# Eight retrieval heads of the second tile in two groups of four, with new engine orders

### Which function is being tuned?

```python
x = x + L0_attn(layernorm(x))            # differential causal attention, 8 heads
x = x + L0_ffn(layernorm(x))             # silu(gate) * up, hidden 1024
x = x + L1_attn(layernorm(x))            # the retrieval: below
x = x + L1_ffn(layernorm(x))             # weights looked up: lut[idx], hidden 688

def entmax15(x):
    x = (x - jnp.max(x, -1, keepdims=True)) / 2.0
    ...                                  # sort, cumulative sums: the threshold tau_star
    return jnp.square(jnp.clip(x - tau_star, 0.0, None))

def L1_attn(hidden):                     # 8 heads of 128, 256 memory rows
    Q = layernorm(hidden, g_state, b_state) @ Wq.T
    mn = layernorm(memory, g_mem, b_mem)
    K, V = heads_of(mn @ Wk.T), heads_of(mn @ Wv.T)
    xi = heads_of(Q)
    for _ in range(3):
        scores = jnp.einsum('bhsd,hnd->bhsn', xi, K) * beta
        w = entmax15(scores)
        xi = jnp.einsum('bhsn,hnd->bhsd', w, V)
    return merge(xi) @ Wo.T
```

### What was edited?

The second tile's heads form two groups (streams `r10`, `r11`), each with thresholds, semaphores and two banks of its own; its output product gets bank 4. The first tile's eight heads stay one group (`r00`). The lists of bank uses belong to the group. All four order strings are new. The methods of `Retrieval` loop over the pairs and quads of their own group.

```diff
--- before.py
+++ after.py
@@ -40,8 +40,8 @@
 EVALS = 4
 TOP = 8
 
-HEAD_GROUPS = ((range(0, RH),),) * QT
-ACT_HEADS = (0, 8, 8, 8, 6)
+HEAD_GROUPS = ((range(0, RH),), (range(0, RH // 2), range(RH // 2, RH)))
+ACT_HEADS = {RH: (0, 8, 8, 8, 6), RH // 2: (0, 4, 4, 4, 3)}
 
 
 
@@ -52,7 +52,8 @@
 
 
 TILE_BANKS = ((5, 6, 7), (4, 0, 1, 2, 3))
-RETRIEVAL_BANKS = ((5, 6, 7), (0, 1, 2, 3))
+RETRIEVAL_BANKS = (((5, 6, 7),), ((0, 1), (2, 3)))
+OUT_BANK = (None, 4)
 
 
 class Memory:
@@ -904,7 +905,8 @@
     def __init__(self, nc, mem, g, ps, t, before):
         self.g, self.ps, self.t, self.before = g, ps, t, before
         name = f"r{t}"
-        self.groups, self.uses = [], []
+        self.groups = []
+        self.out_bank = OUT_BANK[t]
         self.xi = mem.take(f"{name}_xi", [P, RH, P])
         self.norm_x = mem.take(f"{name}_norm_x", [P, C])
         self.hid_T = mem.take(f"{name}_hid_T", [P, KC, P])
@@ -949,22 +951,26 @@
             act.activation(self.hid_T[:, kc, :], self.ps[:, TILE_BANKS[self.t][0], kc * P:(kc + 1) * P], ACT.Identity,
                            scale=self.g.state_gb[:, 0, kc:kc + 1], bias=self.g.state_gb[:, 1, kc:kc + 1]).then_inc(self.hid_ready, 1)
 
+    def bank_out(self):
+        return self.groups[0].bank("out") if self.out_bank is None else self.out_bank
+
     def pe_out(self, pe, quad):
 
-        group, = self.groups
-        pe.wait_ge(group.xi_ready, STEPS * group.QUADS + quad + 1)
-        if quad == 0:
+        n = quad if len(self.groups) > 1 else 0
+        group = self.groups[n]
+        pe.wait_ge(group.xi_ready, STEPS * group.QUADS + quad - n + 1)
+        if quad == 0 and self.out_bank is None:
             group.await_bank(pe, "out")
         for h in range(4 * quad, 4 * quad + 4):
-            last = pe.matmul(self.ps[:, group.bank("out"), 0:C], self.xi[:, h, :], self.g.r_wo[:, h, :],
+            last = pe.matmul(self.ps[:, self.bank_out(), 0:C], self.xi[:, h, :], self.g.r_wo[:, h, :],
                              start=h == 0, stop=h == RH - 1)
         if quad == RH // 4 - 1:
             last.then_inc(self.out_full, 1)
 
     def dve_out(self, dve):
-        X, (group,) = self.g.X[:, self.t, :], self.groups
+        X = self.g.X[:, self.t, :]
         dve.wait_ge(self.out_full, 1)
-        dve.tensor_tensor(X, X, self.ps[:, group.bank("out"), 0:C], ALU.add).then_inc(self.added, 1)
+        dve.tensor_tensor(X, X, self.ps[:, self.bank_out(), 0:C], ALU.add).then_inc(self.added, 1)
 
 
 class Retrieval:
@@ -976,8 +982,9 @@
 
     def __init__(self, nc, mem, g, ps, ends, n):
         self.g, self.ps, self.ends, self.t = g, ps, ends, ends.t
-        self.n, self.heads, self.banks = n, HEAD_GROUPS[ends.t][n], RETRIEVAL_BANKS[ends.t]
+        self.n, self.heads, self.banks = n, HEAD_GROUPS[ends.t][n], RETRIEVAL_BANKS[ends.t][n]
         ends.groups.append(self)
+        self.uses = []
         H = self.H = len(self.heads)
         self.PAIRS, self.QUADS = H // 2, H // 4
         name = f"r{ends.t}{n}"
@@ -1000,26 +1007,25 @@
         self.turn_full, self.turn_taken = sem("turn_full"), sem("turn_taken")
 
     def bank(self, *use):
-        return self.banks[self.ends.uses.index((self.n, *use)) % len(self.banks)]
+        return self.banks[self.uses.index(use) % len(self.banks)]
 
     def await_bank(self, pe, *use):
 
-        at = self.ends.uses.index((self.n, *use)) - len(self.banks)
+        at = self.uses.index(use) - len(self.banks)
         if at < 0:
             return
-        n, kind, *rest = self.ends.uses[at]
-        user = self.ends.groups[n]
+        kind, *rest = self.uses[at]
         if kind == "queries":
-            pe.wait_ge(user.xi_ready, rest[0] + 1)
+            pe.wait_ge(self.xi_ready, rest[0] + 1)
         elif kind == "retrieved":
-            pe.wait_ge(user.xi_ready, user.QUADS * (rest[0] + 1) + rest[1] + 1)
+            pe.wait_ge(self.xi_ready, self.QUADS * (rest[0] + 1) + rest[1] + 1)
         elif kind == "scores":
-            pe.wait_ge(user.base_ready, rest[0] * user.H + 2 * rest[1] + 2)
+            pe.wait_ge(self.base_ready, rest[0] * self.H + 2 * rest[1] + 2)
         else:
-            pe.wait_ge(user.turn_taken, rest[0] * user.PAIRS + rest[1] + 1)
+            pe.wait_ge(self.turn_taken, rest[0] * self.PAIRS + rest[1] + 1)
 
     def act_heads(self, k):
-        return ACT_HEADS[k]
+        return ACT_HEADS[self.H][k]
 
     def await_relu(self, engine, s, k, h):
 
@@ -1191,20 +1197,24 @@
 
 INTERLEAVED = {
     "pe":
-        "a*32 x0 a*2 x0*2 a*8 x0*4 a*3 x0 a*2 x0 a*3 x0 a*3 r0 a r0 a r0*2 a r0*2 x1*10 r1*5 r0*3 r1 r0*7 r1*10 r0*10 "
-        "r1*10 r0*6 x0*2 r1*6 x0 x1*2 x0*5 x1 x0 x1*6",
+        "a*33 x0 a*5 x0*2 a*3 x0*6 a*5 x0 a*5 r00 a*3 r00 a*2 r00*3 x1 r00 x1*9 r10 r11 r10*2 r11*2 r00*10 r10*2 r11*2 r10 r11 "
+        "r10*2 r11*2 r00*10 r10*3 r11*2 r10*2 r11*3 r00*6 x0 r10*2 x0 r11*2 r10 r11 x0 x1*2 x0*4 x1 x0 x1 x0 x1*5",
     "act":
-        "a*5 l*2 a*3 l*2 a*6 l a*2 l*2 a l a*4 x0 l*4 a*4 x0*2 l*4 x0 a x0 a*3 l a l*3 a x0 a*2 r0 a l*2 r0*3 x1 r0*2 x1 "
-        "r0*2 x1 r0*2 x1*2 l*2 r0*4 x1 r0*4 r1*2 r0*5 r1 r0 r1 r0 r1*2 r0*2 r1*2 r0 r1*2 r0*3 r1*4 r0*4 r1*4 r0*4 r1*5 "
-        "r0*2 r1*2 r0*2 r1 l*2 r1 r0*3 r1*4 r0*4 r1*4 r0*2 r1*4 r0 l*2 r1*4 r0*3 r1*4 r0 r1 r0 r1*2 r0*2 r1*2 r0 r1*4 "
-        "r0*3 r1*4 r0*4 r1*4 r0*4 r1 r0 r1 r0*2 r1*2 r0*2 r1*9 x0*4 x1*4",
+        "a*5 l a*3 l*3 a*8 l*2 a l*2 a*5 x0 l*4 a*3 x0*3 l*3 x0 l a*4 x0 a l*4 a*4 r00*3 x1 r00*3 x1*2 r00 x1 r00*3 x1 l*3 "
+        "r00*4 l x1 r00*4 r10 r11 r00*2 r10*2 r00 r11*2 r00*4 r10*2 r00 r11*2 r00 r10 r00 r10 r00 r11 r00*2 r11 r00*4 r10*2 "
+        "r11*2 r00*3 r10 r00 r10*2 r11*2 r10 r00*2 r11*2 r00*2 r10 r11 r00*2 r10*2 r00 r11*2 r00*3 r10*2 r00 r11*2 r00*2 r10*2 "
+        "r11*2 l r00 r10*2 l*2 r11*2 l r10*2 r00 r10*2 r00*2 r11*2 r10 r11*2 r00*4 r11 r10*2 r11*2 r00*4 r10*2 r11*2 r00*4 "
+        "r10*2 r11*2 r00*5 r10*2 r00*2 r11*2 r00*2 r10*3 r11*2 r10 r11*2 r10 r11 x0*4 x1*4",
     "dve":
-        "l*4 a l*4 a*2 x0 l x0 l*7 x0 a x0 l*2 x0 l*2 x0*4 l*3 a l r0*2 a x1 r0 x1 r0*7 x1 r0*3 x1*3 r0*3 x1*2 r0*2 x1 "
-        "r0*4 l r0*6 l r0 r1*2 l r1*8 r0*2 r1 r0 r1*2 r0 r1*3 r0*6 r1*6 r0*6 r1*6 r0*6 r1 l r0*6 r1 r0 r1*15 r0*2 r1*6 "
-        "r0*3 r1*6 r0*5 r1 l*2 r0*6 r1*10 r0*6 r1*6 r0*6 r1*6 r0 r1*7 x0*2 l x0 x1 x0 x1*2 x0*3 x1*4",
+        "l*4 a l*3 a l a x0 l x0 l*5 x0 l*2 x0 a x0*2 l x0*2 l x0 l*4 a l*2 a x1 r00*2 x1 r00*8 x1*3 r00*4 x1 r00*2 x1*2 r00*2 "
+        "x1 r00*4 l r00*6 r10*2 r11*2 r10*2 r00 r10 r11*2 r10 r11 l r11 r10*4 r11*2 r00*2 r11 r00 r11 r10*2 r00*7 r10 r11*2 r10 "
+        "r11 r00 r11 r00*3 r10 r00*2 r10*2 r11 r10 r11 r00 r11*2 r00 r10 r00*4 r11 l*2 r00*6 r10*2 r11*2 r10*3 r11 r10 r11 r00 "
+        "r11*2 r10*4 r11*4 r00 r10*3 r00 r10 r11*3 r00 r11 r10*3 r00 r10 r11*2 r00 r11 r10 r11 l r00*3 r11 r00*2 l r10 r00*2 "
+        "r10 r00*2 r10 r11*2 r00*2 r10 r11*2 r10 r11 r10 r00 r11 r00*3 r10 r00*2 r10*2 r11 r10 r11*2 r00 r11 r00*5 r10*4 r11*3 "
+        "r00 r11 r10*4 l r11*4 r10 r11 x0*4 x1*3 x0*3 x1*4",
     "pool":
-        "l*8 x0 l*12 x0 x1 l*3 r0*4 l x1 r0*4 r1*4 r0*2 r1*2 r0*2 r1*2 r0*4 r1*4 l*4 r1*4 r0*4 r1*2 r0*2 r1*2 r0*2 r1*4 "
-        "x0 x1",
+        "l*8 x0 l*8 x0 l*4 x1 l*4 r00*4 x1 r00*4 r10*2 r11*2 r10*2 r11*2 r00*2 r10*2 r11*2 r00*2 r10*2 r11*2 r00*4 l*4 r10*2 "
+        "r11*2 r10*2 r11*2 r10*2 r11*2 r10*2 r11*2 r00*4 r10*2 r11*2 r00*2 r10*2 r11*2 r00*2 r10*2 r11*2 r10*2 r11*2 x0 x1",
 }
 
 
@@ -1262,8 +1272,9 @@
     yield "dve", ("out", t)
 
 
-def retrieval_parts(t):
-    at, pairs, quads = (t, 0), RH // 2, RH // 4
+def retrieval_parts(t, n):
+    H = len(HEAD_GROUPS[t][n])
+    at, pairs, quads, on_act = (t, n), H // 2, H // 4, ACT_HEADS[H]
     for quad in range(quads):
         yield "pe", ("queries", *at, quad)
         yield "act", ("queries", *at, quad)
@@ -1272,15 +1283,15 @@
             for engine in ("pe", "dve", "act"):
                 yield engine, ("scores", *at, s, pair)
         for k in range(EVALS + 1):
-            on_dve = [pair for pair in range(pairs) if 2 * pair + 2 > ACT_HEADS[k]] if k else []
+            on_dve = [pair for pair in range(pairs) if 2 * pair + 2 > on_act[k]] if k else []
             for pair in on_dve:
                 yield "dve", ("relus", *at, s, k, pair)
             for pair in range(pairs):
-                if 2 * pair < ACT_HEADS[k]:
+                if 2 * pair < on_act[k]:
                     yield "act", ("relus", *at, s, k, pair)
             if k == EVALS:
                 break
-            whole = [pair for pair in on_dve if 2 * pair >= ACT_HEADS[k]]
+            whole = [pair for pair in on_dve if 2 * pair >= on_act[k]]
             for pair in whole + [pair for pair in range(pairs) if pair not in whole]:
                 yield "dve", ("stats", *at, s, k, pair)
             yield "dve", ("sums", *at, s, k)
@@ -1311,7 +1322,7 @@
 def engine_orders():
 
```

(7 more changed lines are left out.)

### What did one profiled run look like?

How to read it: one execution, slowest core, us unless ns; L and a number is a source line. 1 busy time by engine, 2 the same in 40 slices (tenths; PEclk the granted TensorE clock), 3 DMA queues, 4 the chain that set the end, 5 groups by cost and what they waited for, 6 DMA issues and landing times.

```text
span 277.3 us, 4243 instructions; the slowest of 8 cores (271.4 to 277.3 us)
## 1 busy us (share of the span) xinstructions
PE 208.2 (75%) x1422; PEld 168.8 (61%) x1422; DVE 195.5 (70%) x515; ACT 189.2 (68%) x398; POOL 63.8 (23%) x172
## 2 busy tenths in 40 slices
PE   7399996999999999896669200988609700999996
PEld 7277873676686868685559100867408600899884
DVE  2446685647659859887998999797899999550311
ACT  2134583586767994588668899999889699972110
POOL 6311180313341350223220122110611122120100
PEclk9889998699999999999999955897956965699999
DMA  6579970800000000000000000000000000000000
GB/s 149 147 225 283 272 204 15 304 1 2 0 2 0 2 1 2 0 2 1 0 0 1 0 0 0 2 0 1 0 1 2 0 0 1 1 4 0 2 19 19
DMA packets 9062, 11.58 MB, mean 42 GB/s; under 512 B 1824, under 2 KB 7504, under 8 KB 9040
## 3 DMA queue, kind: packets, MB, share of 16 engines
q1 hardware_dynamic: 7504, 10.45, 12.6%
q10 hardware_dynamic: 1536, 0.86, 1.3%
HBM read 11.04 MB, written 0.26 MB: 41 GB/s over the span
## 4 chain that ended last, share of the span: by engine, by line
PE 46%; DVE 20%; ACT 11%; POOL 3%; issue 2%
DVE r_stats L1128 12%; PE banks L866 10%; PE banks L688 8%; ACT r_over L1109 7%; PE banks L718 7%; PE banks L1058 6%; PE banks L889 5%; PE banks L1074 3%; PE banks L959 2%; PE banks L1178 2%; DVE r_top L1083 2%; PE banks L1046 1%; ACT r_scores L1099 1%; DVE r_s L1140 1%; DVE r_mean_sq L1136 1%
## 5 line engine op out<-in xcount | busy, mean ns | idle before, releaser
L1109 ACT ACTIVATE r_over<-r_scores,r_nt 128x256 f32<-128x256 f32 x180 | 74.6, 497 | 10.9 <-POOL r_nt L1169 9.6
L1128 DVE BATCH_NORM_STATS2 r_stats<-r_over 128x6 f32<-128x512 f32 x72 | 46.4, 686 | 7.8 <-ACT r_over L1109 7.0
L1178 PE MATMUL banks<-ident,r_over 128*128 128x128 f32 x96 | 17.1, 343 | 44.2 <-ACT r_over L1109 41.7
L1178 PEld LDWEIGHTS banks<-ident,r_over 128*128 128x128 f32 x96 | 14.6, 179 | 47.2 <-issue 43.9
L702 ACT ACTIVATE probs<-banks 128x896 f32<-128x896 f32 (+2 forms) x24 | 19.4, 810 | 15.9 <-PE banks L692 9.7
L1074 PE MATMUL banks<-r_K,r_xi 128*128 128x256 f32 x96 | 24.1, 395 | 6.5 <-ACT r_scores L1099 4.2
L688 PE MATMUL banks<-qT,kT 64*128 64x256 f32 (+3 forms) x192 | 26.5, 394 | 1.8 <-PEq L78 1.8
L1156 POOL TENSOR_TENSOR r_s_sq<-r_s 128x8 f32<-128x8 f32 x24 | 4.8, 198 | 94.7 <-DVE r_s L1140 94.7
L1058 PE MATMUL banks<-r_scores,r_V 128*128 128x128 f32 x192 | 25.8, 298 | 0.7 <-ACT r_scores L1184 0.7
L1058 PEld LDWEIGHTS banks<-r_scores,r_V 128*128 128x128 f32 x192 | 24.9, 213 | 1.6 <-ACT r_scores L1184 1.4
L1074 PEld LDWEIGHTS banks<-r_K,r_xi 128*128 128x128 f32 x96 | 17.6, 194 | 10.7 <-issue 5.4
(11 more groups left out here) (142 smaller groups left out, 380.6 us busy)
## 6 DMA issues: line engine op xcount, KB each, us to landing
x_ctx<-in_x_ctx SPq DMA_DIRECT2D x4, 256.0 KB, 8.7
w_gate<-in_w_gate SPq DMA_DIRECT2D x1, 1024.0 KB, 11.5
w_up<-in_w_up SPq DMA_DIRECT2D x1, 1024.0 KB, 12.8
w_down<-in_w_down SPq DMA_DIRECT2D x1, 1024.0 KB, 17.6
r_wq<-in_Wq SPq DMA_DIRECT2D x1, 1024.0 KB, 6.2
r_wo<-in_Wo SPq DMA_DIRECT2D x1, 1024.0 KB, 9.5
idx<-in_gate_idx SPq DMA_DIRECT2D x1, 688.0 KB, 16.9
idx<-in_up_idx SPq DMA_DIRECT2D x1, 688.0 KB, 12.5
```

What stands on the lines that cost most here:

```text
L1109: act.activation(self.over[:, h, :], self.S[:, h, :], ACT.Relu, bias=self.vec["nt"][:, h:h + 1]).then_inc(self.act_relu, 1)
L1128: dve.bn_stats(self.stats[:, h:h + 2, :].rearrange("p a b -> p (a b)"), over[:, h:h + 2, :].rearrange("p a b -> p b a")).then_inc(self.sta ...
L1178: last = pe.transpose(self.ps[:, self.bank(*use), (h % 2 * MC + c) * P:(h % 2 * MC + c + 1) * P], self.over[:, h, c * P:(c + 1) * P], self ...
```

### What were the times without the change?

| | before |
|---|---|
| time, median of 3 | 278.93 us |
| the profiled execution: span of its slowest core | 277.3 us |
| spans of the 8 cores in it | 271.4 to 277.3 us |
| busy: TensorE, VectorE, ScalarE, GpSimd | 208.2, 195.5, 189.2, 63.8 us |
| chain that ended last: TensorE, VectorE, ScalarE, GpSimd | 46%, 20%, 11%, 3% |
| costliest groups: ScalarE relu (line 1109), VectorE statistics (line 1128) | 74.6 us in 180, 46.4 us in 72 |

### What happened to the run time?

Slower: a run takes 1.4% more time than it did.

The changed kernel takes 282.5 us (median of 18 runs) against 278.72 us; the ratio is 1.0136 with an interval of 1.0106 to 1.0166. It is slower by 3.8 us, where the prediction had 1.5 us.

The account below looks back on a forecast made before the run. VectorE and ScalarE were taken to bound the retrieval loops, TensorE alone the end. Of 8.5 us added VectorE work about 4 vanish and 4.5 lengthen the stage; less 3 at the end gives about +1.5: 280.4 us, range 275.5 to 285.5.

Parts of the forecast that it names:

- a small loss, 1.5 us: Whole kernel: about +1.5 us, to 280.4 us; chances 0.28 faster by over 1%, 0.34 within 1%, 0.38 slower.
- VectorE bounds the loop together with ScalarE: Two tiles' retrieval loops, about 128 to 246 us: VectorE 103.72 and ScalarE 103.52 us busy in 118; TensorE half idle.
- Twelve more rounds at 0.71 us, 8.5 us of work, about half of it hidden: Tile two's threshold step, once per group: 712 ns a round, 8.5 us more VectorE work, 4.5 of it lengthening the stage.
- the time when VectorE isn't busy: Retrieval loops: 14.3 us of gaps between small operations and waits at the loop's ends, absorbing about 4 of 8.5 us.
- Splitting tile two's last turn, retrieval and output takes 3 us off the end behind the loop: After the last threshold: half of turn (1.75), retrieval (3.77) and output (3.46) left; up to 4.5 us gained, 3 counted.
- The new orders elsewhere move little: Order strings elsewhere: little effect; lookup work in VectorE's stream keeps its place, apart from one or two pieces.
- a third chain: Retrieval loops: three chains fill each other's waits for GpSimd's threshold; at strongest 8 of 8.5 us absorbed, about 275 us.

### Why was the prediction too small?

The prediction forecast a small loss, 1.5 us, as the sum of a longer loop and a shorter end. The direction came, the size did not: 3.8 us. The loop is here what lies between the start of the second tile's normalisation and the end of the last relu on VectorE, the end is what lies behind it. Point by point:

- **VectorE bounds the loop together with ScalarE: confirmed for VectorE.** It was busy 100.9 of 114.0 us there. With twelve chained rounds of four small operations put into the old kernel, with no group and no new order, its loop grew by 4.2 us and its time by 1.34% (1.0071 to 1.0197); the change itself cost 1.36%. ScalarE was busy 100.7 us there, but no run tried its part.
- **Twelve more rounds at 0.71 us, 8.5 us of work, about half of it hidden: near.** The rounds with four columns are 0.66 us each. On the profiled cores VectorE was occupied 5.3 us longer and waited 1.5 us less; the loop grew by 3.4 us (114.0 to 117.4, medians of the cores), where 4.5 were forecast. The nearness is in part luck: the prediction hid 4 us in the time when VectorE isn't busy, and only 1.5 came out of its waits. The rest was hidden within VectorE's queue, where the statistics of one chain stand between the small operations of another, as in this timeline of VectorE in the changed kernel:

```profile
230.70 0.65 DVE L1134 BATCH_NORM_STATS2 r_stats<-r_over 128x6 f32<-128x512 f32 x1
231.38 0.16 DVE L1142 TENSOR_TENSOR r_mean_sq<-r_stats 128x4 f32<-128x4 f32 x1
231.58 0.17 DVE L1146 SCALAR_TENSOR_TENSOR r_s<-r_mean_sq,r_stats 128x4 f32<-128x4 f32 x1
231.66 0.69 DVE L1134 BATCH_NORM_STATS2 r_stats<-r_over 128x6 f32<-128x512 f32 x1
232.27 0.15 DVE L1152 SCALAR_TENSOR_TENSOR r_den<-r_s,r_stats 128x4 f32<-128x4 f32 x1
232.46 0.18 DVE L1156 RECIPROCAL r_rden<-r_den 128x4 f32<-128x4 f32 x1
```

  `r_s` starts at 231.58 and the next chain's statistics, which don't wait for it, at 231.66; two dependent operations stand 0.20 us apart.
- **Splitting tile two's last turn, retrieval and output takes 3 us off the end behind the loop: the step that failed.** It took 0.5 us off (31.4 to 30.9). The prediction let TensorE's last row of work begin with the second tile's last turn, and counted half of the turn, retrieval and output as done ahead, without asking whether TensorE had a gap left for the earlier group. That gap ends where the first tile's last turns begin, at 235.86 us before and 238.97 after on the profiled cores; from there TensorE works in one row in both kernels, 41.4 us and 40.6 (medians). Group one's last relus end at 248.10 us, 9 us into that row and only 2.4 ahead of group two's, and its turns follow at once. So the split work is all still in the row, and moving its last turns up in TensorE's order could not have changed that. The row does set most of the end: with about 3.5 us of group one's work left out behind its last thresholds the end fell by 2.3 us. Whether an order of the other engines could bring group one 9 us forward was not tried.
- **The new orders elsewhere move little: mostly so.** The loop starts 0.5 us later (129.1 to 129.6 us), less than the cores differ by. With the groups in the old orders the loop was 116.7 us and the time 0.82% over that of before, so the new orders add some 0.7 us to the loop. One piece of VectorE's lookup did leave its place, as the prediction allowed: it takes 0.75 us, stood behind the loop and stands in it now.

The main cause of the loss is thus the threshold's small operations, which now run once for each group on an engine that was nearly full: VectorE's queue in the loop is 5.3 us longer (106.3 to 111.6 us without its waits), and of the 50 instructions that it has more there 48 are these rounds'. With the groups alone, in the old orders, the loop grew by 2.7 of the 3.4 us, and such rounds alone, chained into the old kernel, lengthened its loop by 4.2, though they take more of the queue there (0.63 us each, by estimate 7.6 us). They need not be all of it. With two of the four operations left out of each round of the changed kernel, so that VectorE had as many small ones as before the change, the loop was still 115.7 us, 1.7 us over that of before, and VectorE waited 4.7 us for scores where the kernel before waits 0.9. How these 1.7 us divide between the lookup piece, the groups' longer way through GpSimd (33.3 us busy in the loop for 22.2), their banks and the orders was not tried. Above all, a third chain found little to hide: VectorE had waited only 7.7 us in 114.

### What carries over to other kernels?

Before work is split into more chains to hide latency, count the waits of the engine that runs the chains' small operations: the split can win at most those, here 7.7 us, and it pays for every operation whose cost doesn't shrink with its width. A gain at the end counts only if the early part is ready while the engine that sets the end still has a gap; read from its timeline where its last gap ends, here 9 us too early.

### What did the runs show of the hardware?

A small VectorE operation costs its queue by whether the next one waits for it, not by the duration that the trace shows. Operations on 128x4 show about 0.16 us each in both cases; with no wait between them two start 0.07 us apart, in a chain 0.20 us apart. Forty-eight of them lengthened the loop by 1.2 us without waits and by 4.2 us in chains. Half of those without waits also stood where the round waits anyway: with two of them between, a dependent operation of the round started 0.23 us behind the one it waits for, against 0.20 us otherwise. So busy time can't simply be added up: the independent ones raised VectorE's busy time far less than 48 times 0.16 us, as their spans overlap (102.97 us in that loop for 100.89).

The Trainium skill's Perfetto Trace Analysis, section DVE / Act Engine Instruction, says that the reported end of an instruction is the acknowledgement of its write, and that the next may begin before that; the starts 0.07 us apart under spans of 0.16 us agree. The Trainium skill's VectorE: DVE Perf Modes, section The DRAIN you can't avoid, says of a row of eight copies that a semaphore after each costs nothing extra. That agrees with the operations without waits: each of them signalled a semaphore too, and two started 0.07 us apart. The 0.20 us came where the next one waited for the result.
